# Expanding the self-attention keys by head: four ScalarE copies, or one ScalarE copy and one GpSimd multiply

## What was changed

ScalarE now makes a plain copy of the transposed keys from PSUM to a new SBUF tile `kT` (128x256) in one activation. GpSimd reads `kT` and writes `kself` in one multiply of two broadcast operands. That step stands first in GpSimd's turn, and it handles the pair that ScalarE copied at the end of its turn before. TensorE's score matmuls wait for the new semaphore `kexp_done`; the matmuls that reuse bank 5 wait for `kT_copied`.

```diff
+        kT = sb("kT", D)
...
+            def expand_self(j, p):
+                after(pool, s_sc[1], j)
+                pool.wait_ge(kT_copied, j + 1)
+                gp.tensor_tensor(kself[:, :].rearrange("p (g h k) -> p g h k", g=4, h=HQ),
+                                 kT[:, :].rearrange("p (g k) -> p g k", g=4).unsqueeze(2).to_broadcast([P, 4, HQ, SEQ]),
+                                 cst[:, CONST["head_self"]].unsqueeze(1).unsqueeze(3).to_broadcast([P, 4, HQ, SEQ]),
+                                 ALU.mult).then_inc(kexp_done, 1)
...
             def body(do):
+                do(expand_self, 2)
                 do(slot_of, 3)
                 do(rstd_h1, 3)
                 do(rstd_x1, 1)
...
-            def expand_kT(j, p):
-                after(act, s_sc[1], j)
-                act.wait_ge(qkT_ready, j + 1)
-                k_of = B[5][:, D:2 * D].rearrange("p (g k) -> p g k", g=4)
-                head_of = cst[:, CONST["head_self"]]
-                for n in range(HQ):
-                    last = sc.activation(kself[:, :].rearrange("p (g h k) -> p g h k", g=4, h=HQ)[:, :, n, :], k_of, ACT.Copy,
-                                         scale=head_of[:, n:n + 1])
-                last.then_inc(kself_done, 1)
+            def copy_kT(j, p):
+                after(act, kexp_done, j)
+                copy(kT[:, :], B[5][:, D:2 * D], qkT_ready, j + 1, kT_copied)
...
                 do(copy_qT, 1)
-                do(expand_kT, 1)
+                do(copy_kT, 1)
...
             def scores_self(h):
                     pe.wait_ge(qT_copied, j + 1)
-                    pe.wait_ge(kself_done, j + 1)
+                    pe.wait_ge(kexp_done, j + 1)
...
             def weigh_self(h):
                     pe.wait_ge(pT_copied[h], j + 1)
-                    pe.wait_ge(kself_done, j + 1)
+                    pe.wait_ge(kT_copied, j + 1)
```

More of the change, by code:

```diff
@@ L212, in build @@
         lpart_done = [sem(f"lpart_done{c}") for c in "qkv"]
-        (qkT_ready, kself_done, qT_copied, ckv_ready, ckT_copied, cv_copied, pv_ready, rden_done, att_done, attT_ready,
+        (qkT_ready, kT_copied, qT_copied, ckv_ready, ckT_copied, cv_copied, pv_ready, rden_done, att_done, attT_ready,
          atthi_done, attlo_done, dense_ready, latt_done, h1_done, ss2_done, v2_done, rstd2_done) = map(sem, (
-             "qkT_ready", "kself_done", "qT_copied", "ckv_ready", "ckT_copied", "cv_copied", "pv_ready", "rden_done",
+             "qkT_ready", "kT_copied", "qT_copied", "ckv_ready", "ckT_copied", "cv_copied", "pv_ready", "rden_done",
              "att_done", "attT_ready", "atthi_done", "attlo_done", "dense_ready", "latt_done", "h1_done",
              "ss2_done", "v2_done", "rstd2_done"))
+        kexp_done = sem("kexp_done")
         s_sc, sub_done, p_done, pT_ready, pT_copied = (two(sem, n) for n in (
```

## What the kernel has to compute

```
x = rms_norm(hidden_states, ln_in_w)
mixed = where(vm, x @ v_qkv, x @ l_qkv)          # two experts, chosen by token
q, k, v = heads(split(mixed, 3), NH=16, HD=16)
q, k = apply_rotary(q, k, position_ids, l)
ctx = sdpa(q, k, v, causal=True)                 # softmax(q k^T / 4) v, by head
hidden_states = residual + where(vm, ctx @ v_dense, ctx @ l_dense)
hidden_states = hidden_states + cross_attention(hidden_states, encoder_outputs)
hidden_states = hidden_states + where(vm, mlp_v, mlp_l)
```

## Baseline

| | |
|---|---|
| median of 3 runs | 881.76 us (881.27 to 882.94) |
| profiled execution | 881.76 us, span 879.9 us, mean granted TensorE clock 0.967 |
| busy share of the span | PE 93%, PE weight load 77%, DVE 69%, ACT 56%, POOL 50% |
| chain that ended last, by engine | PE 57%, DVE 18%, DMA 7%, issue 6%, ACT 4%, SyncE queue 3%, POOL 3% |
| in the chain, one turn | DMA mlp_raw<-in_mlp_w from 316.65 us, 2.39 us |
| ACT copy of the queries, one turn | 313.25 us, 0.36 us |
| POOL root of stage 0 in that turn | 313.75 us, 0.56 us |
| DVE update of x1 (L920) in that turn | 315.24 us, 0.48 us |
| PE wait for DVE att (L876), 200 to 590 us | 6.8 us in 22 waits |

### Profiler output for the unedited kernel

How to read it: one execution, slowest core, us unless ns; L and a number is a source line. 1 busy time by engine, 2 the same in 40 slices (tenths; PEclk the granted TensorE clock), 3 DMA queues, 4 the chain that set the end, 5 groups by cost and what they waited for, 6 DMA issues and landing times.

```text
span 879.9 us, 23553 instructions
## 1 busy us (share of the span) xinstructions
PE 817.6 (93%) x7263; PEld 681.3 (77%) x7264; DVE 604.0 (69%) x1363; ACT 489.2 (56%) x1365; POOL 438.7 (50%) x994
## 2 busy tenths in 40 slices
PE   3599999999999999999999999999499999999994
PEld 2467777777777777777777777777289999999994
DVE  3677887888888888888878888787234544445442
ACT  3446666666666666666666666666233434344431
POOL 1335455454444445454554545544246666666652
PEclk7789999999999999999999999999689999999998
DMA  7011111211121111211112111110001111111110
GB/s 222 25 38 48 42 41 50 60 52 40 40 62 53 44 40 40 66 51 41 40 43 65 52 40 40 49 43 20 19 26 36 39 38 39 36 42 36 42 37 17
DMA packets 49981, 40.74 MB, mean 46 GB/s; under 512 B 17728, under 2 KB 47362, under 8 KB 49954
## 3 DMA queue, kind: packets, MB, share of 16 engines
q1 hardware_dynamic: 45730, 31.84, 12.9%
q0 software_dynamic: 4224, 8.56, 3.2%
HBM read 25.14 MB, written 8.55 MB: 38 GB/s over the span
## 4 chain that ended last, share of the span: by engine, by line
PE 57%; DVE 18%; DMA 7%; issue 6%; ACT 4%; SPq 3%; POOL 3%; POOLq 0%; ACTq 0%; DVEq 0%
PE bank L1100 35%; PE bank L1107 10%; DMA mlp_raw<-in_mlp_w 5%; DVE rot L946 4%; PE bank L1250 4%; DVE mx L866 4%; DVE bank L868 2%; PE bank L1234 2%; PE bank L1084 2%; PE bank L1298 2%; DVE qk L931 2%; DVE att L876 1%; ACT probs L653 1%; POOL rstd L415 1%; ACT junk L577 1%
## 5 line engine op out<-in xcount | busy, mean ns | idle before, releaser
L461 POOL TENSOR_TENSOR rot<-qk,trig 128x256 f32<-128x256 f32 x64 | 58.6, 935 | 91.1 <-DVE qk L931 91.1
L866 DVE TENSOR_REDUCE mx<-bank 128x8 f32<-128x512 f32 x128 | 87.8, 686 | 8.8 <-PE bank L1234 3.7
L868 DVE TENSOR_TENSOR bank<-bank,mx 128x512 f32<-128x512 f32 x128 | 89.5, 699 | 4.4
L1107 PEld LDWEIGHTS bank<-cst,probs 128*128 128x128 f32 x512 | 58.9, 142 | 40.2 <-issue 23.5
L1100 PE MATMUL bank<-mlp_hi,dense_hi 128*128 x264 | 87.8, 335 | 1.4 <-DVE dense_lo L1044 1.1
L413 POOL TENSOR_TENSOR v<-ss,eps 128x1 f32<-128x1 f32 x129 | 27.7, 215 | 121.0 <-ACT junk L577 115.0
L1100 PE MATMUL bank<-qkv_hi,x1hi 128*128 128x512 f32 x192 | 85.0, 442 | 0.0
L1100 PE MATMUL bank<-mlp_lo,dense_hi 128*128 x264 | 84.3, 321 | 0.0
L1107 PE MATMUL bank<-cst,probs 128*128 128x128 f32 x512 | 81.4, 282 | 2.7 <-ACT probs L679 2.4
L407 POOL TENSOR_TENSOR tick<-nhalf 1x1 f32<-1x1 f32 x261 | 48.3, 185 | 65.4 <-DVE probs L1050 41.6
L415 POOL TENSOR_TENSOR rstd<-v,nhalf 128x1 f32<-128x1 f32 x129 | 72.7, 563 | 10.1
(11 more groups left out here) (220 smaller groups left out, 2379.1 us busy)
## 6 DMA issues: line engine op xcount, KB each, us to landing
xcT<-in_xcT SPq DMA_DIRECT2D x32, 192.0 KB, 2.4
vbd<-v_row SPq DMA_DIRECT2D x128, 34.0 KB, 1.9
mlp_raw<-in_mlp_w SPq DMA_DIRECT2D x32, 134.0 KB, 2.3
xin<-in_x SPq DMA_DIRECT2D x32, 128.0 KB, 2.1
h_rows<-h SPq DMA_DIRECT2D x32, 128.0 KB, 1.8
vbd<-cv_row SPq DMA_DIRECT2D x128, 18.0 KB, 1.8
cin<-in_ctx SPq DMA_DIRECT2D x32, 64.0 KB, 2.6
mlp_lo<-in_qkv_w SPq DMA_DIRECT2D x2, 768.0 KB, 7.6
```

The costliest lines, as they stand in the source:

```text
L461: gp.tensor_tensor(dst[:, :, lo:lo + HD // 2], src[:, :, hi:hi + HD // 2], trig[:, HD + lo:HD + lo + HD // 2].unsqueeze(1).to_broadcast([P ...
L866: ve.tensor_reduce(ms, s3, AX.X, ALU.max).then_inc(m_done, 1)
L868: ve.tensor_tensor(s3, s3, ms.unsqueeze(2).to_broadcast([P, HH, SEQ]), ALU.subtract).then_inc(done[h], 1)
L1107: last = te.transpose(dst[:, t * P:(t + 1) * P], src[:, t * P:(t + 1) * P], ident)
```

## Timing with the edit

Run time went up by 1.4%.

The changed kernel takes 895.29 us (median of 4 runs, 894.96 to 895.63) against 882.35 us for the kernel before beside it (median of 4 runs). The ratio is 1.0144, 95% interval 1.013 to 1.0157: slower by 12.9 us. Spread over the 31 turns from one of the 32 pairs to the next that is 0.42 us a turn.

A forecast was written before the change was run, and what follows sets the result against it. The prediction took a loop through several engines, including the MLP weight transfer, to bound the kernel, not ScalarE. To 881.8 us it added 1 us for sharing and 0.5 for filling and draining: 883.3 us, range 879.0 to 890.0.

The forecast's parts named there:

- ScalarE's relief reaches nothing: ScalarE, each pipelined turn: 1.2 us less work (38 us over the kernel) only lengthens its 0.98 us wait for TensorE at x1hi.
- kself is ready in time: GpSimd's new 1.90 us instruction ends near 316.2; TensorE asks for kself at 316.95, so 0.7 us is spare.
- The later roots and bookkeeping on GpSimd cost nothing: GpSimd's waits of 1.20 and 1.42 us absorb the 1.9 us delay; critical root on time with 0.7 us left.
- the old loop: Wait chain: TensorE context product, SyncE loads, MLP weight transfer, ScalarE square, GpSimd root, exponentials, VectorE rotation, TensorE; about 17.5 us a turn.
- The collision on the x1 update costs 0.3 us: New GpSimd instruction overlaps VectorE's h1 and x1 updates; sharing may delay x1 by 0.3 us; 1 us allowed over the kernel.
- TensorE's wait for att takes the delay up: Later in the turn, TensorE's 0.3 us wait for att mostly takes up a 0.3 us delay at x1.
- Filling and draining costs 0.5 us: While the pipeline fills and drains, the longer route to kself is exposed, costing 0.5 us.
- The strongest contrary case in the prediction: Context copies start 1.2 us earlier; a tenth of a microsecond reaches the loop each turn, giving 878.5 us; faster 0.20.

## Review

### Why the prediction was wrong

The main cause: in each turn VectorE's update of x1, which reads two full tiles from SBUF, comes while GpSimd's new multiply is running, SBUF to SBUF. It is held until the multiply ends, and takes 1.25 us instead of 0.48. TensorE needs x1 right behind it. With GpSimd occupied for 2.24 us by one-element instructions in place of the 1.91 us multiply (kself then keeps a constant, everything else in the change stays), the update took 0.48 us and the kernel 882.34 us, against 882.13 us for the kernel before and 895.29 us for the change. With the full multiply kept, but started only behind the update, the update took 0.48 us as well; the kernel took 908.78 us, because TensorE then waited 0.84 us a turn for kself (17.7 us in 21 turns).

- **ScalarE's relief reaches nothing: right.** It was foreseen that the 1.2 us taken off ScalarE in each turn would only lengthen its waits for TensorE. They did grow: at its copy x1hi the wait rose from 1.04 to 1.70 us a turn (22.8 us in 22 turns, 35.8 in 21), and a new one of 0.54 us stands before its copy catthi. The kernel with the relief and without the multiply ran at 0.9999 of the time before (0.9986 to 1.0012), and with the multiply kept and ScalarE made busy again the kernel took 894.97 us, as without that work.
- **kself is ready in time: right.** GpSimd's multiply took 1.91 us (1.90 foreseen) and ended at 324.32 us, where TensorE began the scores at 325.60.
- **The later roots and bookkeeping on GpSimd cost nothing: right.** The root on the old loop was to start on time with 0.7 us left; in the changed kernel GpSimd still waits 0.80 us before it. The one-element run displaces the roots by more than the multiply does, and loses nothing.
- **The collision on the x1 update costs 0.3 us: this term was mis-sized.** That h1 and x1 lie under the multiply was seen. But the delay was put at 0.3 us a turn, from the idea of two engines sharing. It was 0.775 us (1251 less 476 ns), as the update stands still for as long as the multiply still has to run. While the pipeline fills, where more of the multiply was left, it took 1.78 us, with the same end 0.28 us after the multiply's. h1 was not affected at all (484 ns in both kernels).
- **TensorE's wait for att takes the delay up: this step failed.** That wait hardly gave way, and a wait for x1 came on top. Engine and line, what was waited for, us in total, times, longest, from 200 to 590 us; the first row is the kernel before:

```profile
PE bank L1107 <- DVE att L876: 6.8, 22, 0.4
PE bank L1113 <- DVE x L926: 6.5, 21, 0.4
PE bank L1113 <- DVE att L882: 5.2, 21, 0.3
```

The wait for att is 0.31 us a turn before and 0.25 after. att, the self-attention output that VectorE divides by its softmax sums, is made from TensorE's own product in the same turn: when TensorE is late, att is late too, and the wait moves along with it. What did absorb some of the delay is the distance between the update's end (315.72) and TensorE's use of it in the kernel before:

```profile
315.24 0.48 DVE L920 SCALAR_TENSOR_TENSOR x<-fused,rstd,normw_bc 128x256 f32<-128x256 f32 x1
...
315.85 0.37 PEld L1107 LDWEIGHTS bank<-cst,x 128*128 128x128 f32 x2
316.08 0.38 PE L1107 MATMUL bank<-cst,x 128*128 128x128 f32 x2
```

The prediction allowed 0.1 us here, which is the distance to the weight load at 315.85. The matmul itself starts at 316.08, 0.36 us behind the update, and in the changed kernel about 0.05 of that is left. 0.775 less 0.31 is some 0.46 us. Measured from the start of TensorE's product of the context to its matmul on x1, the mean of 21 turns rose from 3.44 to 3.91 us, by 0.47. Less the 0.06 that att gave back, that is 0.41 us a turn; from one x1 update to the next a turn grew from 18.17 to 18.58 us (mean of 22 turns). The prediction had put a turn at 17.5 us, which the kernel before does not show either.

- **Filling and draining costs 0.5 us, by the longer way to kself: mis-sized, and another cause.** From the first x1 update to the second the changed kernel takes 19.34 us against 18.04, 1.3 us more. There the first multiply holds a VectorE cast of 33 elements for 1.88 us instead of 0.17, and VectorE has work without a break from it to the second x1 update. In the whole, the x1 updates from first to last take 13.7 us longer and the kernel 12.9; where 0.8 us came back behind them was not followed.
- **The loop that sets the time moved.** The loop before ran through the transfer of the MLP weights. ScalarE's wait for that transfer was 21.4 us in 21 turns before and is 10.4 in the changed kernel. The chain now runs through TensorE and VectorE alone: l_att, h1, x1, TensorE, the rotation, att and TensorE again. The prediction gave the x1 update one microsecond in all and took the rest of its reckoning from the old loop.

The strongest contrary case in the prediction, a tenth of a microsecond a turn won by ScalarE's earlier copies (878.5 us), did not come: the run with one-element instructions in place of the multiply had the same short ScalarE block and took 882.34 us.

The Trainium skill, page "SBUF — State Buffer", section "Who interferes with whom", says that a VectorE instruction with two SBUF inputs contends with a GpSimd instruction that reads SBUF, that the one that issues first keeps the shared port for its whole instruction while the other fully blocks, and that a VectorE instruction with at most one SBUF input (outside certain modes) does not contend. This case's traces agree on each point: x1 1251 ns against 476, its end 0.28 us behind the multiply's from both starting points, and l_att and h1, which read one of their two full tiles from PSUM, at 484 ns in both kernels. One VectorE cast with a single SBUF input was held as well (1.88 us against 0.17); no trace shows in which mode it ran. Nor does a run separate the multiply's reads of SBUF from its writes.

### What to carry to other kernels

Before work is moved to GpSimd, list the VectorE instructions that will run beside it and look at where each full operand lies: those with two in SBUF may have to wait for the rest of GpSimd's instruction, so a long GpSimd instruction is a long hold, however short the other is. A cast from SBUF to SBUF was held here too. With half of the tile written by GpSimd, so that its multiply ended as the x1 update started, and half by ScalarE, the kernel lost 0.2% where the whole on GpSimd cost 1.4%. Slack on one engine's wait may be counted against a delay only if what it waits for does not itself start from the delayed instruction.

### What the runs showed of the hardware

- The hold works in both directions, and small instructions feel it too: behind the x1 update, GpSimd's addition of one element took 0.38 us and its 128x1 copy 0.42 us, where both take 0.18 elsewhere. In the other direction, fourteen one-element GpSimd instructions in a row left the update at 0.48 us.
- Two full operands are not the only case. While the pipeline fills, a VectorE cast of 33 elements, one SBUF tile to another, starts 0.04 us behind the multiply and ends with it; in the kernel before it takes 0.17 us:

```profile
41.67 1.89 POOL L472 TENSOR_TENSOR kself<-kT,cst 128x1024 f32<-128x1024 f32 x1
41.71 1.88 DVE L854 CAST is_l<-not_v 1x33 int32<-1x33 f32 x1
```

- Who starts first decides. The 128x512 rotation on VectorE, which reads two tiles from SBUF, takes 1.24 us in 30 of 32 turns of both kernels. In the last turn of both, while the pipeline empties, it starts 0.04 us ahead of GpSimd's rotation and takes 0.69 us. GpSimd's first half then takes 1.23 us, where its median is 0.73. In the changed kernel:

```profile
612.09 0.69 DVE L952 TENSOR_TENSOR rot<-qk,trig 128x512 f32<-128x512 f32 x1
612.13 1.91 POOL L463 TENSOR_TENSOR rot<-qk,trig 128x256 f32<-128x256 f32 x2 [1.20 <-DVE qk L937]
```

So the kernel before already paid for one such meeting in each turn. What it would gain from turning that order round was not tried.
